# Gated attention and product-key experts on eight cores: a load that waits, and four reorderings

### What does this kernel compute?

```python
# x: (16, 128, 256), ctx (ssm_states): the same shape
def attention(h, s):            # h = layernorm(x)
    q = heads(concat([s, h], -1) @ Wq)            # 32 heads of 8
    k, v = heads(h @ Wk), heads(h @ Wv)           # 8 heads, each for 4 of q
    sk, sv = heads(s @ Wsk), heads(s @ Wsv)
    scores = q @ concat([sk, k]) / sqrt(8) + alibi
    scores = where(mask, scores, -inf)            # causal; 64 back for s, 32 back for h
    return (softmax(scores) @ concat([sv, v])) @ Wo

def experts(h):                 # 4 heads, 2 x 128 keys, 2048 experts
    q1, q2 = split(h @ Wq)
    s1, i1 = top_k(q1 @ keys1, 8)
    s2, i2 = top_k(q2 @ keys2, 8)
    final, which = top_k(all pairs s1 + s2, 8)    # 8 of 64 pairs
    e = i1[which] * 128 + i2[which]
    hidden = silu(h . e_down[e]) * relu(final)
    return sum(hidden * e_up[e])

x = x + tanh(g_xattn) * attention(layernorm(x), ctx)
x = x + tanh(g_ffn) * experts(layernorm(x))
```

### Which lines change?

SyncE waits for the eight exps of the first batch before it issues the loads of `down_sb` and `up_sb`. `project_v(1)` moves on PE from before `query(0)` to between `near_rest(1, 1)` and `near_windows(1, 2, 3)`, and its copies on ACT move with it; two `keep_warm` matmuls stand in its old place. On ACT the exps of heads 6 and 7 come ahead of `o_copy(1, 0)`. On DVE, `one_hots(0)` takes the hot matrices, the two divisions and the second batch's residual and normalisation in another order; the `hidden` groups around `transpose_o(1)`, `project_o(1)` and `transpose_xn2(1)` are dealt out anew. Some tiles move to other PSUM banks, with their waits.

```diff
--- before.py
+++ after.py
@@ -180,11 +180,11 @@
         xn_ps = [banks[:, 0, 0:KC * T], banks[:, 3, KC * T:2 * KC * T]]
         q_ps = [[banks[:, 2, 0:T], banks[:, 3, 0:T]], [banks[:, 3, 0:T], banks[:, 5, 0:T]]]
         k_ps = [[banks[:, 5, 0:KALL], banks[:, 4, 0:KALL]], [banks[:, 4, 0:KALL], banks[:, 4, KALL:2 * KALL]]]
-        v_ps = [banks[:, 3, 0:NBLK * NKV * D], banks[:, 5, 0:NBLK * NKV * D]]
+        v_ps = [banks[:, 3, 0:NBLK * NKV * D], banks[:, 4, 0:NBLK * NKV * D]]
         max_at = [[0, 2, 6, 4], [0, 6, 4, 0]]
-        near_bank = [[0, 6, 0, 4], [6, 2, 6, 4]]
-        less_ps = [[banks[:, 2, :], banks[:, 2, :]], [banks[:, 3, :], banks[:, 0, :]]]
-        v_sum_ps = [[banks[:, 6, :], banks[:, 2, :]], [banks[:, 1, :], banks[:, 0, :]]]
+        near_bank = [[0, 6, 0, 4], [6, 2, 6, 0]]
+        less_ps = [[banks[:, 2, :], banks[:, 2, :]], [banks[:, 3, :], banks[:, 5, :]]]
+        v_sum_ps = [[banks[:, 6, :], banks[:, 2, :]], [banks[:, 4, :], banks[:, 5, :]]]
         out_ps = [[banks[:, 0, :], banks[:, 1, :]], [banks[:, 2, :], banks[:, 3, :]]]
         x_ps = [banks[:, 7, :], banks[:, 1, :]]
         att_ps = [banks[:, 2, :], banks[:, 6, :]]
@@ -305,6 +305,7 @@
             load(iotas[:, :], c_iota[:, :], iota_loaded)
             load(fwq_sb[:, :, :], fwq.rearrange("(k p) n -> p k n", p=128), fwq_loaded)
             load(keys_sb[:, :, :], keys_t[:, :, :], keys_loaded)
+            sp.wait_ge(near_exp, NKV)
             load(down_sb[:, :, :], down_t.rearrange("(k p) n -> p k n", p=128), down_loaded)
             load(up_sb[:, :, :], up.rearrange("(a p) n -> p a n", p=128), up_loaded)
             for b in range(B):
@@ -429,19 +430,18 @@
             k_copy(1, 0)
             k_copy(1, 1)
             xn2_copy(0)
-            v_copy(1)
             fq_copy(0)
             sims_copy(0)
             less_copy(1, 0)
             near_exps(1, (0, 1, 2, 3))
+            v_copy(1)
             less_copy(1, 1)
-            near_exps(1, (4, 5))
+            near_exps(1, (4, 5, 6, 7))
             o_copy(1, 0)
-            near_exps(1, (6, 7))
+            o_copy(1, 1)
 
             act.wait_ge(pool_cleared, 1)
             nc.scalar.activation(silu_table[:, :], half_neg[:, :], ACT.Silu)
-            o_copy(1, 1)
             silus(0, (0,))
             o_t_copy(1)
             silus(0, (1, 2))
@@ -618,18 +618,21 @@
                 for half, qs in enumerate(halves):
                     v.tensor_tensor(hot1[b][:, qs], numbers(iota1, 4 * NI1), paired(ib[:, 0, :], half, 4 * NI1),
                                     ALU.is_equal).then_inc(hot1_made, 1)
-                if b == 0:
-                    att_normalise(1, 1)
                 for half, qs in enumerate(halves):
-                    v.tensor_tensor(hot2[b][:, qs], numbers(iota2, NK), paired(ib[:, 1, :], half, NK), ALU.is_equal)
+                    if b or half == 0:
+                        v.tensor_tensor(hot2[b][:, qs], numbers(iota2, NK), paired(ib[:, 1, :], half, NK), ALU.is_equal)
+                    if b == 0 and half == 0:
+                        att_normalise(1, 0)
+                        att_normalise(1, 1)
                     dve.wait_ge(hot1_made, 2 * b + half + 1)
+                    if b == 0 and half == 1:
+                        att_residual(1)
+                        ffn_stats(1)
                     for part in range(3):
-                        if b == 0 and (half, part) == (0, 1):
-                            att_residual(1)
-                            ffn_stats(1)
-                        if b == 0 and (half, part) == (0, 2):
+                        last = weighed(v, b, half, part)
+                        if b == 0 and (half, part) == (1, 0):
                             ffn_norm(1)
-                        last = weighed(v, b, half, part)
+                            v.tensor_tensor(hot2[b][:, qs], numbers(iota2, NK), paired(ib[:, 1, :], half, NK), ALU.is_equal)
                     last.then_inc(hots_ready, 1)
 
             def activations(b):
@@ -684,7 +687,6 @@
             ranks_of = top_best(*pairs)
             names = top_names(0, *ranks_of)
             top_places(0, *names)
-            att_normalise(1, 0)
             one_hots(0)
             best = top_halves(1)
             pairs = top_pairs(1, best)
@@ -743,7 +745,7 @@
                 if b == 0:
                     pe.wait_ge(wv_loaded, 16)
                 else:
-                    pe.wait_ge(q_ready[1], NC)
+                    pe.wait_ge(max_taken, NPAIR + 3)
                 for blk in range(NBLK):
                     for k in range(KC):
                         for i in range(NSRC):
@@ -780,8 +782,6 @@
                 elif (b, p) == (1, 1):
                     pe.wait_ge(o_t_low, 1)
                     pe.wait_ge(o_t_high, 1)
-                elif (b, p) == (1, 2):
-                    pe.wait_ge(v_ready, B)
                 elif (b, p) == (1, 3):
                     pe.wait_ge(max_taken, NPAIR + 1)
                 for h in range(2):
@@ -817,7 +817,7 @@
                 elif (b, c) == (1, 0):
                     pe.wait_ge(sims_ready, 1)
                 else:
-                    pe.wait_ge(max_taken, NPAIR * B)
+                    pe.wait_ge(max_taken, NPAIR + 3)
                 mm(less_ps[b][c], less_base[:, :], bident[:, :].unsqueeze(1).broadcast_to([128, NBLK, 128]), start=True, stop=False)
                 pe.wait_ge(max_split, NC * b + c + 1)
                 for n in range(NBLK):
@@ -851,7 +851,7 @@
                 elif (b, p) == (1, 2):
                     pe.wait_ge(near_exp, NKV + 2)
                 else:
-                    pe.wait_ge(max_taken, NPAIR + 3)
+                    pe.wait_ge(max_taken, NPAIR * B)
 
             def near_window(b, p, n):
                 for row, keys, m, at, _ in pieces(n):
@@ -892,8 +892,6 @@
                     pe.wait_ge(v_ready, b + 1)
                 if s == 1:
                     pe.wait_ge(less_ready, NC)
-                elif s == 2:
-                    pe.wait_ge(max_taken, NPAIR * B)
                 elif s == 3:
                     pe.wait_ge(less_ready, NC * B)
                 pe.wait_ge(near_exp, NG4 * (s + 1))
@@ -1034,9 +1032,9 @@
             near_rest(0, 2)
             near_rest(0, 3)
             times_v(0, 0)
-            project_q(1, (0,))
             times_v(0, 1)
             outputs(0, 0)
+            project_q(1, (0,))
             outputs(0, 1)
             project_q(1, (1,))
             project_k(1, 0)
@@ -1046,7 +1044,7 @@
             keep_warm(2, banks[:, 1, :])
             max_both(1, 0)
             transpose_xn2(0)
-            project_v(1)
+            keep_warm(2, banks[:, 4, :])
             query(0)
             sub_keys(0)
             less_rows(1, 0)
@@ -1054,9 +1052,9 @@
             near_windows(1, 0, 1)
             near_rest(1, 0)
             near_rest(1, 1)
+            project_v(1)
             near_windows(1, 2, 3)
             less_rows(1, 1)
-            keep_warm(2, banks[:, 1, :])
             near_rest(1, 2)
             near_rest(1, 3)
             times_v(1, 0)
@@ -1065,14 +1063,14 @@
             hidden(0, 0, (0, 1))
             outputs(1, 1)
             hidden(0, 0, (2, 3))
-            hidden(0, 1, (0,))
+            hidden(0, 1)
             transpose_o(1)
-            hidden(0, 1, (1, 2))
+            hidden(0, 2, (0, 1))
             project_o(1)
-            hidden(0, 1, (3,))
-            hidden(0, 2)
-            hidden(0, 3)
+            hidden(0, 2, (2, 3))
+            hidden(0, 3, (0, 1))
             transpose_xn2(1)
+            hidden(0, 3, (2, 3))
             query(1)
             sub_keys(1)
             hidden(1, 0)
```

### What did one profiled run look like?

One profiled execution on the slowest core, in us unless ns is written; L12 is line 12 of the kernel. 1 busy time (PEld: TensorE's weight loads), 2 busy tenths in 40 slices (PEclk: granted clock), 3 DMA queues, 4 the chain that ended last, 5 costly groups with the idle time before them and its releaser, 6 DMA issues.

```text
span 105.8 us, 3012 instructions; the slowest of 8 cores (102.3 to 105.8 us)
## 1 busy us (share of the span) xinstructions
PE 93.6 (88%) x1316; PEld 74.8 (71%) x1316; DVE 62.6 (59%) x211; ACT 30.2 (29%) x66; POOL 6.2 (6%) x14
## 2 busy tenths in 40 slices
PE   7699999995299998999694999989999999999990
PEld 2159776563287966967443888979999978998870
DVE  0305579620010567759998096794999999963001
ACT  0420202578022031580747822415622110000000
POOL 7700200000000002000000000300000000000000
PEclk9999999999967999999999999999999999999999
DMA  2999999996000000000000000000000000001001
GB/s 73 216 283 285 344 313 304 315 351 198 5 6 0 0 3 6 0 6 0 6 0 3 6 0 0 0 0 6 0 3 6 0 0 0 0 6 49 0 0 50
DMA packets 5037, 7.53 MB, mean 71 GB/s; under 512 B 480, under 2 KB 3904, under 8 KB 4768
## 3 DMA queue, kind: packets, MB, share of 16 engines
q1 hardware_dynamic: 4304, 6.55, 19.9%
q10 hardware_dynamic: 720, 0.79, 3.0%
HBM read 7.08 MB, written 0.26 MB: 69 GB/s over the span
## 4 chain that ended last, share of the span: by engine, by line
PE 75%; DVE 10%; issue 5%; DMA 4%; ACT 3%; POOL 1%; SPq 0%; DVEq 0%
PE banks L706 30%; PE banks L1013 13%; PE banks L986 12%; PE banks L1004 5%; DMA small<-small_in 4%; PE banks L952 4%; PE banks L759 3%; DVE top_i L556 2%; PE banks L933 2%; PE banks L968 2%; DVE top_s L547 2%; PE banks L916 1%; DVE hots L619 1%; ACT probs L372 1%; PE banks L923 1%
## 5 line engine op out<-in xcount | busy, mean ns | idle before, releaser
L986 PE MATMUL banks<-xn_t,down_sb 128*128 128x128 f32 x128 | 15.5, 276 | 0.0
L986 PEld LDWEIGHTS banks<-xn_t,down_sb 128*128 128x128 f32 x128 | 14.8, 192 | 0.2
L1013 PE MATMUL banks<-up_sb,hs 128*128 128x256 f32 x64 | 14.6, 383 | 0.0
L1013 PEld LDWEIGHTS banks<-up_sb,hs 128*128 128x128 f32 x64 | 11.9, 190 | 1.8 <-DVE hs L641 0.2
L706 PE MATMUL banks<-probs,v_near 128*32 128x128 f32 x128 | 6.3, 310 | 4.9 <-issue 3.1
L372 ACT ACTIVATE probs<-banks 128x512 f32<-128x512 f32 x16 | 8.5, 599 | 5.0 <-PE banks L706 4.9
L759 PE MATMUL banks<-const-bfloat16-1.0 128*128 128x512 bf16 x24 | 8.6, 506 | 0.8 <-PEq L1182 0.8
L706 PEld LDWEIGHTS banks<-probs,v_near 128*32 128x32 f32 x128 | 4.3, 124 | 5.9 <-issue 5.7
L408 ACT ACTIVATE hs<-banks 128x512 f32<-128x512 f32 x8 | 4.8, 603 | 12.5 <-PE banks L986 12.5
L487 DVE TENSOR_TENSOR q_op<-banks,small 128x512 f32<-128x512 f32 x4 | 2.7, 689 | 9.4 <-PE banks L706 9.4
L706 PE MATMUL banks<-q_op,k_op 32*32 32x128 f32 (+1 forms) x224 | 7.0, 280 | 1.2 <-DVE m_neg L496 1.0
(11 more groups left out here) (104 smaller groups left out, 151.4 us busy)
## 6 DMA issues: line engine op xcount, KB each, us to landing
down_sb<-down_t SPq DMA_DIRECT2D x1, 2048.0 KB, 13.4
up_sb<-up SPq DMA_DIRECT2D x1, 2048.0 KB, 20.3
fwq_sb<-fwq SPq DMA_DIRECT2D x1, 512.0 KB, 7.1
ctx_sb<-ctx_t ACTq DMA_DIRECT2D x2, 128.0 KB, 4.7
x_in<-x SPq DMA_DIRECT2D x2, 128.0 KB, 4.7
wq_sb<-wq ACTq DMA_DIRECT2D x1, 256.0 KB, 4.7
wq_sb<-wq SPq DMA_DIRECT2D x1, 256.0 KB, 6.0
wo_sb<-wo SPq DMA_DIRECT2D x1, 256.0 KB, 6.5
```

Source lines behind the costliest of these rows:

```text
L986: last = nc.tensor.matmul(banks[:, 4 + c % 2, i * T:(i + 1) * T], down_sb[:, k, a * NK:(a + 1) * NK], xn2_t[b][:, k, :], start=(k == 0), s ...
L1013: last = nc.tensor.matmul(up_ps[b][:, 0:HID], hs[b][:, a, :], up_sb[:, a, :], start=(a == 0), stop=(a == NI1 - 1))
```

### How fast was the old version?

| | before |
|---|---|
| time, median of 3 runs (lowest to highest) | 108.56 us (107.64 to 109.39) |
| the profiled execution: its time / span of its slowest core | 107.61 us / 105.8 us |
| spans of the 8 cores | 102.3 to 105.8 us; core 0: 104.6, core 5: 102.3, core 6: 105.8 |
| busy on the slowest core: PE, DVE, ACT | 88%, 59%, 29% |
| DMA: bytes moved, mean busy share of the engines | 7.53 MB; 0.9 or more from 2.6 to 23.8 us, 0.6 to 26.5 us, then next to none |
| the instruction queue q8 | 10 packets, 0.16 MB |
| landing after issue: `down_sb`, `up_sb` | 13.4 us, 20.3 us |
| eighth exp of the first batch done (ACT) | 26.2 us |
| granted clock of PE on the slowest core | full, but for 0.9 and 0.6 to 0.7 in two slices between 31 and 37 us |

### Did it help?

Run time went down by 3.8%.

The kernel after the change takes 103.91 us (median of 4 runs, 103.58 to 104.07; a fifth took 103.04), the kernel before 108.28 us (4 runs, 107.64 to 109.39). The medians differ by 4.4 us; the ratio is 0.9615 with a 95% interval of 0.954 to 0.969, which is 4.2 us. Some executions of one and the same kernel are slower than the rest, with a lower clock on the cores of one die, and the ratios here leave them out.

A forecast was written before the change was run, and what follows sets the result against it. PE hardly waits after 60 us, so gains lie earlier. The hole's gain, less 1.2 us, plus 0.3 us ends core 6 3.9 us sooner, core 0 2.2 and slowest: 3.4 in all, 105.2 us, range 102.9 to 107.9.

The forecast's parts named there:

- the hole: First batch's attention: PE's 3.15 us stop on core 6, instruction fetch behind the load; closing wins 4.8 us, core 0 3.1.
- the 1.2 us that were to be given back: Instructions fetched between 28 and 41 us now meet the moved weight load: 1.2 us of the gain lost.
- core 0, not core 6, would set the time afterwards: End of the kernel: core 0 ends 2.2 us sooner at 102.4 and is slowest; core 6 ends at 101.9.
- The reorderings: Values' matmuls, near windows, exps ahead of the copy and reordered tail together: 0.3 us won.
- The values' projection out of the path to the query: The values' matmuls leave the path to the query: 0.5 us won.
- the near windows' later wait: Near windows wait for the last maxima, 1.2 us later, less 0.7 us of dropped fillers: 0.5 us lost.
- two filler matmuls of 0.7 us: Two filler matmuls go, credited with 0.7 us against the near windows' later wait for the last maxima.
- The last exps ahead of the copy: Exps put ahead of the copy shorten PE's 1.79 us wait: 0.8 us won.
- The reordered tail: Closes a 0.46 us wait, opens one of 1.0 us before the second normalisation's transposes: 0.5 us lost.
- The strongest way to no gain: A fetch between 28 and 41 us held as long, hole and clock loss only move: 108.3 us; within 2% 0.27.

### Why was the prediction right, and which step missed?

The forecast was 105.2 us, with a range of 102.9 to 107.9, and 103.91 us was measured. The main cause of the gain is shown. PE (TensorE) had run out of instructions, for 1.24 to 3.15 us on every core, in the middle of the first batch's product with the values, because the 16 KB packet with the next ones was held while 4 MB of experts' weights streamed in at some 350 GB/s. With those loads waiting for the first batch's eight exps, that packet starts at 20.2 to 22.3 us instead of 23.7 to 26.1, and the stop is gone. The wait alone, put into the kernel before, took 104.46 us (ratio 0.967); the change without the wait took 107.75 us (ratio 1.002); 16 small matmuls more at the head of PE's program, in the kernel before, moved the stop ahead by exactly 16 matmuls on seven cores, and the eighth had none.

- The reading of the hole as a held instruction fetch was right. Its worth was put at 4.8 us on core 6 and 3.1 us on core 0; the stretch that holds it, from the second batch's first transposes to those of the first batch's second normalisation, shrank by 5.7 us (24.11 to 18.39) and 3.4 us (21.82 to 18.39). In that are the stop itself, the slower clock that five of the eight cores were granted behind it (on core 6 the 83 matmuls behind took 5.26 us against 3.64 at full clock), and a rest that no term of the sum held: 0.3 us on core 0, 0.4 on core 5, which with a stop of 2.60 us and a full clock gained 3.0, and 0.9 on core 6, of which 0.25 us is an earlier short stop. The lower clock of core 6 lies right behind its stop, in the two slices from 29.1 to 34.4 us of the profile before (each slice is 2.65 us), and not between 31 and 37 us, as the table of that profile has it:

```profile
PEclk9999999999967999999999999999999999999999
```

- The step that missed is the 1.2 us that were to be given back, because instructions fetched between 28 and 41 us would now meet the load. They do meet it: the fourth packet starts 11.8 to 14.0 us after the third, where it was 8.6 to 10.9 before, so it is held too, by 2.3 to 4.6 us if its place against the transposes of the first batch's second normalisation (`transpose_xn2(0)`) is compared core by core. But no stop follows. PE ran through the 127 matmuls ahead of the old stop in 4.2 us, less than a held packet needs. In the later stretch, with its long float32 projections, one packet's worth lasts it some 8 us, an estimate from the 7.9 to 8.4 us between the fourth and the fifth packet where the same reorderings ran with the load early. A hold of 4.6 us and the 2.3 to 2.6 us from a packet's start to its first instruction fit into that. Without this term the sum would have been 4.6 us, with core 0 still the slowest at 101.2 us, and the time 104.0 us. That this is within 0.1 us of the 103.91 measured is in part luck, as the terms miss one by one and a late core set the span.
- That core 0, not core 6, would set the time afterwards was a guess about one run. In the profile after the slowest is core 1, which is only 2 us later than the rest, from its first transposes on; the others lie at 99.8 to 101.2 us.
- The reorderings were put at 0.3 us together and are worth 0.18. Its parts have the signs that were given. The values' projection out of the path to the query was worth its 0.5 us: the wait for the maxima ends 0.56 us sooner, counted from the same transposes. For the near windows' later wait 0.5 us was taken off, after crediting two filler matmuls of 0.7 us that go. That credit was wrong: they stood inside the wait for the copy of the query rows, which PE still waits for 0.68 us without them. The masked scores of the last two pairs start 0.78 us later against the `xn2` transposes (13.48 us behind them, before 12.70), where the two terms together said no difference. The last exps ahead of the copy won 1.3 us and not 0.8 (the wait fell from 1.79 to 0.45 us). The two misses nearly cancel. The reordered tail closed its 0.46 us wait and opened one of 1.18 us, where 1.0 was forecast; by the places in the timeline it cost 0.29 us and not 0.5. The `hidden` matmuls put ahead of the transposes end before the normalisation does. Moving the first part of the second batch's query projection behind `times_v(0, 1)`, which the prediction did not speak of, opened a wait of 0.38 us for an exp; the stretch up to `transpose_xn2(0)` takes 0.08 us longer than with the load's wait alone (18.39 against 18.31 us).
- The strongest way to no gain, that a later packet is held as long and the hole only moves, was half true: the packet is held, the hole does not move with it. What was overlooked is that the hold must be set against how long PE lives on what it has.

### What carries over to other kernels?

A wait of PE that has no releaser, and that stands after the same matmul on every core while its time differs, may be a wait for instructions: look at the packets of the instruction queue and whether a large load is under way when one is due. A load that isn't needed for another 30 us is better started where PE works slowly through its program (here the float32 projections), and not over a stretch of hundreds of short matmuls; the moment of its start was worth some twenty times all the reorderings of this change (3.6 us against 0.18). Some small instructions put at the head of an engine's program are a cheap test: here the stop moved ahead by as many matmuls as were put in, and a wait that belongs to a place of the program would have stayed.

### What did the hardware show that was not expected?

- The next packet starts about when PE crosses into the one before it, where no load is in the way. In the kernel after, core 6 passed the border after the 17th matmul of `near_windows(0, 1)` at about 20.6 us and the next, the old place of the stop, at about 24.9; its packets start at 20.62 and 25.42. On the eight cores the packets start from 0.1 us ahead to 0.6 us behind the border, and once, on core 1, 1.3 us behind. So only one packet is ahead by these times, and the time from a packet's start to the first instruction out of it is 2.25 to 2.60 us where PE was waiting for it, of which the packet itself takes 0.9 to 1.5.
- While a load ran, the second packet started 3.4 to 5.4 us after its border in the kernel before (26.14 us on core 6, against 20.62 us after the change). What holds it, the turns of the queues or the memory, no run here separates.
- A stop of the same length does not always cost the clock. The stop of 2.60 us left core 5 at full clock from 24 to 32 us, while core 3, also 2.60 us, was granted 0.57 of it from 28 to 32 us, so mostly the lower of the two levels, 1.2 GHz and not 2.4.

```profile
28.00:32.00 4.00, 4.00 (x57) 0.57 0.01 4
...
28.00:32.00 4.00, 3.88 (x69) 1.00 0.00 0
```

These are rows of PE's windows in the kernel before, of core 3 and of core 5: window in us, its length, PE busy and its matmuls, the granted clock as a share of full speed, DMA share, GB/s. The Trainium skill, in "TensorE: Matmul & The Clock Gate", section "Part 1: The HAM clock gate", says that the array's clock depends on how busy PE has been recently. By that rule a fall behind the stop is what is to be expected, and core 3 agrees; core 5, and core 0, which lost clock behind a stop of only 1.50 us, show that the length of the stop alone does not decide it.
